# GpSimd multiplies v by k ahead of the scan, VectorE multiplies by q after it

### What is the reference?

```python
def step(S, inp):
    qt, kt, vt, gt = inp
    S = S * jnp.exp(gt)[..., None] + kt[..., None] * vt[..., None, :]
    ot = jnp.einsum('bhk,bhkd->bhd', qt, S)
    return (S, ot)
Sf, o = jax.lax.scan(step, S0, (qh, kh, vh, gh))
```

### What does the change do?

GpSimd computes kv = v * k from SBUF for step n + 2 at its turn of step n, once the first scan of step n is done. VectorE scans kv in place, both scans in a row, and then multiplies by q, which now lies in the PSUM bank that held k. `st` is gone; `kv` and `qs` have three buffers each in place of two. Each step has three scatters where it had two to four, and two waits of GpSimd on VectorE's norm chains (`head_dve`, `row_rstd`) are gone. ScalarE fills the bank of q after the last product of a batch; it filled the bank of k after the last kv. Beside the routing a whole recurrence step stands between the small operations, where the second scan stood apart before.

```diff
-        kv = sb("kv", [P, 2, 2, L], F32, att)
-        st = sb("st", [P, 2, 2, L], F32, att)
-        qs = sb("qs", [P, 2, 2, L], F32, att)
+        kv = sb("kv", [P, 3, 2, L], F32, att)
+        qs = sb("qs", [P, 3, 2, L], F32, att)
...
-        SCATTERS = (2, 3, 4, 2, 3, 4, 3, 3)
+        SCATTERS = (3, 3, 3, 3, 3, 3, 3, 3)
...
-            def product(a, u):
-                pool.wait_ge(s["st_ready"], a * 2 * U + (2 * u + 6))
-                pool.wait_ge(s["gla_used"], a * U + (u + 1))
+            def product(n):
+                a, u = divmod(n, U)
+                if u == 0:
+                    pool.wait_ge(s["evac_act"], len(ACT_NTH) * a + ACT_NTH[K_OUT])
+                pool.wait_ge(vr_in[u % 2], a * 16 * U + 32 * (u // 2 + 1))
+                if n > 1:
+                    pool.wait_ge(s["st_ready"], 2 * (n - 2) + 5)
+                if n > 2:
+                    pool.wait_ge(s["qs_ready"], n - 2)
                 pool.sem_inc(s["pool_turn"], 1)
-                nc.gpsimd.tensor_tensor(qs[:, u % 2, :, :], st[:, u % 2, :, :], pair_bc(q_sb[:, TOK(a)]),
-                                        ALU.mult).then_inc(s["qs_ready"], 1)
+                nc.gpsimd.tensor_tensor(kv[:, n % 3, :, :], vrep[:, u % 2, :, :], pair_bc(k_sb[:, TOK(a)]),
+                                        ALU.mult).then_inc(s["kv_ready"], 1)
...
             def step_fn(a, b, c, u):
                 if a is not None:
-                    if u == 0:
-                        pool.wait_ge(s["evac_act"], len(ACT_NTH) * a + ACT_NTH[Q_OUT])
-                    if b and u == 3:
-                        pool.wait_ge(s["head_dve"], (b + 1) * HEAD_STEPS)
-                    if u == 6:
-                        pool.wait_ge(s["row_rstd"], b + 1)
-                    product(a, u)
+                    if a * U + u + 2 < B * U:
+                        product(a * U + u + 2)
...
             def next_banks(a):
-                act.wait_ge(s["kv_ready"], (a + 1) * U + 2)
-                fill_bank(K_BANK, k_sb, a + 1, "k_bank")
                 act.wait_ge(s["st_ready"], (a + 1) * 2 * U + 4)
                 fill_bank(A_BANK, a_sb, a + 1, "a_bank")
+                act.wait_ge(s["qs_ready"], (a + 1) * U)
+                fill_bank(Q_BANK, q_sb, a + 1, "q_bank")
...
             def recurrence(a, u):
-                r = u % 2
-                dve.wait_ge(vr_in[r], a * 16 * U + 32 * (u // 2 + 1))
-                dve.wait_ge(s["st_ready"], a * 2 * U + (2 * u + 2))
-                if u == 0:
-                    dve.wait_ge(s["k_bank"], a + 1)
-                nc.vector.tensor_tensor(kv[:, r, :, :], vrep[:, r, :, :], pair_bc(K_BANK),
-                                        ALU.mult).then_inc(s["kv_ready"], 1)
-                yield
-                dve.wait_ge(s["kv_ready"], a * U + (u + 3))
-                dve.wait_ge(s["qs_ready"], a * U + (u + 1))
+                n = a * U + u
+                dve.wait_ge(s["kv_ready"], n + 3)
                 if u == 0:
                     dve.wait_ge(s["a_bank"], a + 1)
                 for j in range(2):
-                    nc.vector.tensor_tensor_scan(st[:, r, j, :], A_BANK, kv[:, r, j, :], 0.0,
+                    nc.vector.tensor_tensor_scan(kv[:, n % 3, j, :], A_BANK, kv[:, n % 3, j, :], 0.0,
                                                  ALU.mult, ALU.add).then_inc(s["st_ready"], 1)
                     if j == 0:
                         yield
+                dve.wait_ge(s["st_ready"], 2 * n + 6)
+                if n > 2:
+                    dve.wait_ge(s["gla_used"], n)
+                if u == 0 and a == 0:
+                    dve.wait_ge(s["evac_act"], ACT_NTH[Q_OUT])
+                if u == 0 and a > 0:
+                    dve.wait_ge(s["q_bank"], a)
+                nc.vector.tensor_tensor(qs[:, n % 3, :, :], kv[:, n % 3, :, :], pair_bc(Q_BANK),
+                                        ALU.mult).then_inc(s["qs_ready"], 1)
```

More of the change, by code:

```diff
@@ L241, in build_block @@
         O0, O1 = [sum_ps[:, i, :] for i in range(2)]
-        K_BANK, A_BANK = M[3], O1
+        Q_BANK, A_BANK = M[3], O1
         SUM_BANKS = [T0, T1] + M + [O0, O1]
@@ L251, in build_block @@
             scatter zero_slot zero_row bz_neg wv_mean wv_ready dve_max vt_ready vt_out0 vt_out1 prep_done vr_in0 vr_in1
-            k_bank a_bank kv_ready st_ready qs_ready gla_used oT_evac pool_turn act_turn tpo_ready sq_ready
+            q_bank a_bank kv_ready st_ready qs_ready gla_used oT_evac pool_turn act_turn tpo_ready sq_ready
             head_dve on_ready tpb_ready gs_ready og_ready wo_ready xb_ready ms_ready
@@ L584, in mlp_weights @@
                     step(nc.gpsimd.tensor_tensor(w13[:, 1, c, :], raw, w13[:, 0, c, :], ALU.subtract))
-            pool.sem_inc(s["qs_ready"], 2)
-            pool.wait_ge(s["evac_act"], ACT_NTH[Q_OUT])
+            pool.sem_inc(s["kv_ready"], 2)
+            for n in range(2):
+                product(n)
             pool.wait_ge(s["w13_in"], 64)
@@ L590, in _ @@
             for u in range(U):
+                product(u + 2)
                 for p, i in outs_at(u):
@@ L593, in _ @@
                         decay_sum(p)
-                product(0, u)
                 if u == 0:
@@ L723, in take_out @@
                     nc.scalar.activation(ze[:, :], ze[:, :], ACT.Ln, bias=1.0).then_inc(s["z_ready"], 1)
[L724 to L727, removed]
+                if i == K_OUT:
                     nc.scalar.activation(k_sb[:, TOK(p)], bank_of(p, i), ACT.Copy).then_inc(s["evac_act"], 1)
-                if i == Q_OUT:
+                if i == Q_OUT and p == 0:
+                    nc.scalar.activation(Q_BANK, bank_of(p, i), ACT.Copy).then_inc(s["evac_act"], 1)
+                if i == Q_OUT and p > 0:
                     nc.scalar.activation(q_sb[:, TOK(p)], bank_of(p, i), ACT.Copy).then_inc(s["evac_act"], 1)
@@ L1016, in _ @@
             low_rows(1)
-            dve.sem_inc(s["kv_ready"], 2)
             dve.sem_inc(s["st_ready"], 4)
             def recurrence(a, u):
-                r = u % 2
-                dve.wait_ge(vr_in[r], a * 16 * U + 32 * (u // 2 + 1))
-                dve.wait_ge(s["st_ready"], a * 2 * U + (2 * u + 2))
-                if u == 0:
-                    dve.wait_ge(s["k_bank"], a + 1)
-                nc.vector.tensor_tensor(kv[:, r, :, :], vrep[:, r, :, :], pair_bc(K_BANK),
-                                        ALU.mult).then_inc(s["kv_ready"], 1)
-                yield
-                dve.wait_ge(s["kv_ready"], a * U + (u + 3))
-                dve.wait_ge(s["qs_ready"], a * U + (u + 1))
+                n = a * U + u
+                dve.wait_ge(s["kv_ready"], n + 3)
                 if u == 0:
@@ L1038, in recurrence @@
                         yield
+                dve.wait_ge(s["st_ready"], 2 * n + 6)
[7 more added lines that the diff above has]
+                                        ALU.mult).then_inc(s["qs_ready"], 1)
             FIRST = U
-            BETWEEN_SCANS = (6, 4, 3, 20)
-            BESIDE = len(BETWEEN_SCANS)
+            BETWEEN_RECURRENCES = (6, 4, 3, 20)
+            BESIDE = len(BETWEEN_RECURRENCES)
             for u in range(FIRST):
@@ L1061, in recurrences_beside_routing @@
             def recurrences_beside_routing():
[L1062 to L1065, removed]
+                for u, operations in enumerate(BETWEEN_RECURRENCES):
+                    for _ in recurrence(1, u):
+                        pass
                     for _ in range(operations):
                         yield
-                    for _ in rec:
-                        pass
             beside = recurrences_beside_routing()
@@ L1333, in read_out @@
             def read_out(a, u):
-                pe.wait_ge(s["qs_ready"], a * U + (u + 3))
+                pe.wait_ge(s["qs_ready"], a * U + (u + 1))
                 if u % 4 == 0:
@@ L1340, in read_out @@
                     rows_at, off = dd // PER * QUARTER, P - H - dd % PER * H
-                    last = nc.tensor.matmul(O0[rows_at:rows_at + QUARTER, :], sumk[:, off:off + QUARTER], qs[:, u % 2, j, :],
+                    last = nc.tensor.matmul(O0[rows_at:rows_at + QUARTER, :], sumk[:, off:off + QUARTER], qs[:, (a * U + u) % 3, j, :],
                                             start=(dd % PER == 0), stop=(dd % PER == PER - 1), tile_position=(0, rows_at))
```

### What did one profiled run look like?

One profiled execution on the slowest core, in us unless ns is written; L12 is line 12 of the kernel. 1 busy time (PEld: TensorE's weight loads), 2 busy tenths in 40 slices (PEclk: granted clock), 3 DMA queues, 4 the chain that ended last, 5 costly groups with the idle time before them and its releaser, 6 DMA issues.

```text
span 554.8 us, 8869 instructions
## 1 busy us (share of the span) xinstructions
PE 448.3 (81%) x2189; PEld 260.4 (47%) x2190; DVE 317.4 (57%) x624; ACT 233.8 (42%) x527; POOL 290.7 (52%) x221
## 2 busy tenths in 40 slices
PE   2875985326678797897789989999999999999755
PEld 2322431003223452463264557767767767777522
DVE  5577675998798889951755633333333333333107
ACT  3533774101331231133353526656556555655403
POOL 4016686514688788887000005656566656666610
PEclk9977998556797999999799999999999999999969
DMA  8634676977353454318909645766677666664495
GB/s 253 214 109 120 208 277 241 370 260 255 121 174 127 145 171 158 131 72 293 366 2 256 171 151 73 117 109 103 107 110 111 112 108 109 113 106 55 56 276 197
DMA packets 73417, 90.30 MB, mean 163 GB/s; under 512 B 7752, under 2 KB 56488, under 8 KB 73384
## 3 DMA queue, kind: packets, MB, share of 16 engines
q1 hardware_dynamic: 53848, 66.05, 38.7%
q0 software_dynamic: 14448, 19.34, 20.7%
q10 hardware_dynamic: 5088, 4.50, 2.5%
HBM read 50.66 MB, written 39.21 MB: 162 GB/s over the span
## 4 chain that ended last, share of the span: by engine, by line
PE 58%; DVE 17%; issue 10%; POOL 7%; ACT 3%; DMA 3%; DVEq 1%; another core or an unknown queue 0%; POOLq 0%; ACTq 0%; SPq 0%
PE mm_ps L327 33%; PE sum_ps L327 12%; DVE st L1035 3%; POOL qs L574 3%; PE turn_ps L1363 3%; PE mm_ps L1470 3%; DVE kv L1027 3%; PE sum_ps L1341 2%; POOL rows_scratch L608 2%; DVE h_mlp L1172 1%; DMA y_scratch<-y,X 1%; PE mm_ps L1509 1%; PE turn_ps L1509 1%; PE turn_ps L1440 1%; DMA xn<-in_L_attn_x_dram 1%
## 5 line engine op out<-in xcount | busy, mean ns | idle before, releaser
L642 POOL DMA_INDIRECT y_scratch<-y,X x79 | 123.1, 1558 | 141.0 <-ACT y L877 95.5
L327 PE MATMUL mm_ps<-w_gu,xT 128*128 x474 | 102.5, 352 | 1.6 <-DVEq L1253 1.5
L574 POOL TENSOR_TENSOR qs<-st,q_sb 128x1024 f32<-128x1024 f32 x32 | 75.5, 2358 | 38.3 <-DVE st L1035 30.2
L1163 DVE TENSOR_TENSOR xT<-turn_ps,xT 128x256 f16<-128x256 f32 x79 | 33.4, 424 | 87.1 <-ACT xT L788 70.2
L327 PE MATMUL sum_ps<-wd,hT 112*128 x316 | 81.3, 380 | 0.0
L327 PE MATMUL mm_ps<-an2T,w 128*128 128x512 f16 x264 | 66.9, 408 | 13.6 <-DVE h_mlp L1172 7.4
L1035 DVE TENSOR_TENSOR_SCAN st<-sum_ps,kv 128x512 f32<-128x512 f32 x64 | 75.2, 1211 | 3.0 <-POOL qs L574 2.0
L1341 PE MATMUL sum_ps<-qs,sumk 128*32 128x512 f32 x128 | 39.2, 695 | 45.1 <-POOL qs L574 45.1
L608 POOL DMA_INDIRECT rows_scratch<-rows,slot_u x64 | 62.7, 980 | 17.1 <-issue 14.9
L327 PEld LDWEIGHTS mm_ps<-w_gu,xT 128*128 128x128 f16 x474 | 46.0, 97 | 32.6 <-issue 2.7
L1258 DVE SCALAR_TENSOR_TENSOR h<-mm_ps,X,sl 128x224 f32<-128x224 f32 x79 | 35.6, 450 | 40.4 <-ACT sl L861 39.0
(11 more groups left out here) (176 smaller groups left out, 547.3 us busy)
## 6 DMA issues: line engine op xcount, KB each, us to landing
vrep<-v_scratch SPq DMA_DIRECT2D x64, 256.0 KB
rows_scratch<-zrow SPq DMA_DIRECT2D x20, 548.0 KB, 7.4
X<-rows_scratch SPq DMA_DIRECT2D x80, 137.0 KB, 2.7
w_gu<-y_scratch SPq DMA_DIRECT2D x16, 256.0 KB, 6.1
y_scratch<-zrow ACTq DMA_DIRECT2D x6, 640.0 KB, 6.4
w_gu<-in_L_ffn_gate_proj_dram SPq DMA_DIRECT2D x16, 224.0 KB, 5.6
w_gu<-in_L_ffn_up_proj_dram SPq DMA_DIRECT2D x16, 224.0 KB, 6.1
wd<-in_L_ffn_down_proj_dram SPq DMA_DIRECT2D x1, 3136.0 KB, 16.8
```

What stands on the lines that cost most here:

```text
L327: last = nc.tensor.matmul(out_ap, lhsT, rhs, start=(n == 0), stop=(n == len(pairs) - 1))
L574: nc.gpsimd.tensor_tensor(qs[:, u % 2, :, :], st[:, u % 2, :, :], pair_bc(q_sb[:, TOK(a)]), ALU.mult).then_inc(s["qs_ready"], 1)
L642: nc.gpsimd.indirect_dma_start(y_dram[u % 2], bass.IndirectOffsetOnAxis(ap=X[:, u, TOKEN_C:TOKEN_C + 1].bitcast(U32), axis=0), y[:, u, :], ...
L1163: nc.vector.tensor_tensor(xT[:, u % 2, 1, :, :].rearrange("p c n -> p (c n)"), PS[u % 2][:, 0:KC * P], xT[:, u % 2, 0, :, :].rearrange("p ...
```

### What were the times without the change?

| what | value |
|---|---|
| time, median of 3 runs | 554.39 us (552.43 to 555.27) |
| the profiled execution, its own time | 556.99 us |
| its span in the profile | 554.8 us |
| TensorE matmul busy | 448.3 us (81%) |
| VectorE busy | 317.4 us (57%) |
| GpSimd busy | 290.7 us (52%) |
| ScalarE busy | 233.8 us (42%) |
| granted TensorE clock, mean | 0.919 of full speed |

### What happened to the run time?

Run time went up by 2.7%.

The changed kernel takes 570.2 us (median of 10 runs, 568.89 to 571.94) against 555.42 us for the kernel before in the same comparison, a ratio of 1.0268 (95% interval 1.0241 to 1.0296): 14.8 us slower. Measured again on another chip the ratio was 1.0253 (1.0221 to 1.0285). The profiled execution has a span of 567.5 us, where the kernel before had 554.8 us: 12.7 us to be found in the traces.

A forecast was written before the change was run, and what follows sets the result against it. VectorE and GpSimd together were taken to bound the recurrence. About 8 to 9 us there plus 2 to 3 us from the first two batches made about 10 us, giving 545 us, range 538.5 to 553.

The forecast's parts named there:

- The work is only swapped, and every operation keeps its length: In the recurrence, VectorE gives away 1.21 us a step and takes on the same; GpSimd keeps its 2.36 us.
- The first two batches add 2 to 3 us: Early batches: 2 to 3 us gained, as projections wait less behind read-outs and k's bank wait of 5.4 us partly goes.
- VectorE's 7.6 us of idle time and the 4 us behind its last scan can mostly go: From 149 to 243 us and just after VectorE's last scan: removing most of this idle time gains 8 us.
- GpSimd is almost full, and has less to do before its last product: From the third batch, GpSimd sheds two products (5 us) and six scatters (7.6 us), against 3.6 us added: about 9 us.
- What is gained carries to the end: After 243 us VectorE is nearly idle, 4.54 of 23 us, so the recurrence's gain should reach the kernel's end.
- The strongest way to the other side: Recurrence: kv stalls and q's later bank fill cost 1 to 2 us four times; with unwoven routing, 558 us; slower: 0.09.

### Why was the prediction wrong?

The forecast was 545 us; measured were 570.2 us, 2.7% slower than the kernel before, and not faster. The steps of the forecast, in short, and what came of each:

- *The work is only swapped, and every operation keeps its length.* This step failed, and by VectorE's time it is the main cause of the loss. VectorE did the same 377 operations up to the end of the recurrence and ended them 9.9 us later, at 253.07 us in place of 243.17; it was busy 8.8 us longer and idle 1.1 us longer. GpSimd's product kept its 2.36 us and VectorE's product its 1.22 us, but VectorE's small operations on SBUF did not keep theirs: a 0.42 us comparison of the routing took 2.45 us beside a GpSimd product, and an operation of 0.23 us in a norm took 3.11 us. In all VectorE lost 13.2 us to such stops, where it had lost 5.0 us. With the five products beside the routing cut to almost nothing, the routing's operations went back to their shortest, all but one (`lg + eb`, 2.97 us where 0.80 is its shortest), the routing ended 4.9 us earlier, and the ratio to the kernel before fell from 1.027 to 1.017. In the kernel before GpSimd was released by the scans, and VectorE then went on with a product from PSUM and more scans, which no product of GpSimd lengthens; the two waits of GpSimd on the norm chains, which the forecast counted as pure loss, did the same service. Put back, they took 2.8 us off VectorE's busy time from 149 to 243 us and brought the ratio from 1.027 to 1.013; a part of that may be a pause of TensorE that came at another place, which was not tried by itself.
- *The first two batches add 2 to 3 us.* This failed in its sign, and is the second cause. GpSimd, which works in order, had the product for a later step ahead of the sum of the decay; the product waited 8.62 us for its load of v, the sum came 4.0 us late, and the routing started 3.0 us late. With the sum put first, it started 4.2 us earlier and the ratio fell to 1.0115, with the stopped operations all left; so this step alone is worth as much as the waits put back (8.5 and 7.5 us of the 14.8). In the kernel before no product with k had waited for a load, as it was formed two steps later.
- *VectorE's 7.6 us of idle time and the 4 us behind its last scan can mostly go.* Failed. The profile of the kernel before had it: VectorE's scans had waited 2.0 us for GpSimd in the whole run. From 149 to 243 us it idled for ScalarE and TensorE, 1.3 us for the row sums and 1.7 us for the transposes in each batch, and the change takes away neither. Nor was GpSimd's last product on the end of the path: TensorE was in 5.9 us of MLP products at that time, and read out at 250.06 us, 1.8 us after the product was done. VectorE's last scan had ended at 243.17 us, 5.1 us before that product was done and not 4.
- *GpSimd is almost full, and has less to do before its last product.* True and without worth. Its last product began at 237.96 us and not at 245.95, but VectorE used it only at 249.49 us. Of the 45.1 us that TensorE had waited for the product with q, 37 us went, and the last read-out was not earlier for it: VectorE, which it follows, was later.
- *What is gained carries to the end.* It carried as a loss, and grew: 7.6 us at the last read-out, 11.9 us at the first matmul of the experts. TensorE stood 9.5 us right behind the read-out, and the experts' weights were asked for at 267.40 us and not at 251.15; that these were late is not what held the experts, whose first matmul follows the last MLP product by 1.5 us in both kernels. Why TensorE stood is open.
- *The strongest way to the other side: VectorE stalls for kv, and the later fill of q's bank delays each batch's turn; 558 us.* Its sign was right and its mechanism was not: the scans waited for no kv, 3.5 us for the bank of the decay, and the product with q 1.1 us in all. Its third part, the routing no longer woven between the scans, cost some 1.2 us.

With the decay's sum first, the products beside the routing released one step ahead and the two waits put back, the same arithmetic took 559.67 us, 0.7% above the kernel before (555.68 us); on the same chip the changed kernel took 569.24 us. So 9.6 of its 13.6 us are the place of GpSimd's work in time: beside which operations of VectorE it runs, and behind which load it waits. How they divide between these two was not shown, as the gains overlap. The remaining 4 us are not divided either: stopped operations that are left (10.0 us against 5.0 us), 2.0 us between read-out and experts, and what the lower granted clock of TensorE cost (0.91 from 149 to 243 us, where the kernel before had 0.95).

### What carries over to other kernels?

Before moving a GpSimd operation that reads SBUF, list what VectorE runs beside it: in these traces operations with a PSUM input, and reductions, passed; small ones with all inputs in SBUF stood until it was done (0.42 us became 2.45 us), and a wait that looks idle may be what keeps them apart. An idle share on a bottleneck engine is a gain only if its releaser is what the change touches; the row's "idle before" tells. An engine that works in order should do what others wait for ahead of what may wait for a DMA. When an operation seems slow, compare it with the shortest of its kind: a wait can lie inside its duration.

### What did the runs show of the hardware?

- A stopped VectorE operation can last longer than the GpSimd operation it waits for: 3.11 us beside a product of 2.35 us, as its own record starts 0.67 us before the product's and ends 0.1 us after it. A scatter's record (174.09 to 175.05 us) runs into that product; beside other scatters small operations kept their 0.16 us, so why the stop begins before the product is open.
- One-input operations on SBUF are stopped too: a `tensor_scalar` of 4 columns took 3.08 us in place of 0.17, and ended within 0.1 us of a product that had begun at 139.58 us.
- The loads of v, 512 KB a step behind the zero fills, landed up to 15 us after they were issued (issued at 108.43 us, used at 123.60, after GpSimd had waited 5.87 us for them), with the DMA share at 0.75 from 97 to 149 us.
- Between 248 and 268 us every profiled execution has a pause of TensorE that other engines see as one or two waits of 4 to 12 us; with GpSimd's waits put back it came after the issue of the experts' weights and not before, TensorE's program being the same. Its cause is open. TensorE's clock fell with it: behind the pause of the changed kernel 12 MLP matmuls took 5.28 us, later ones of their kind 2.76 us, and the mean granted clock from 260 to 270 us was 0.52, close to the lower of its two levels (1.2 of 2.4 GHz), after TensorE had stood 9.47 us.
